# Two gather-and-sum stages and two transformer layers of a graph kernel as engine loops of five groups a round

**Trace summary.** One profiled execution on the slowest core, in us unless ns is written; L12 is line 12 of the kernel. 1 busy time (PEld: TensorE's weight loads), 2 busy tenths in 40 slices (PEclk: granted clock), 3 DMA queues, 4 the chain that ended last, 5 costly groups with the idle time before them and its releaser, 6 DMA issues.

```text
span 2986.6 us, 42134 instructions
## 1 busy us (share of the span) xinstructions
PE 1965.5 (66%) x10220; PEld 1713.7 (57%) x10220; DVE 1643.9 (55%) x5782; ACT 891.8 (30%) x2543; POOL 2129.1 (71%) x2168
## 2 busy tenths in 40 slices
PE   2677778885333333313998567888887577777785
PEld 1355556554333333312887457777887477777784
DVE  9988887775322222257555245545544744455445
ACT  0044445554000000001011234444443444444441
POOL 3777677777777777778777777777775377777771
PEclk9999999999555555555555757767666777777765
DMA  2000000001322222220000144444445344444432
GB/s 86 2 4 5 4 5 5 5 5 47 98 76 80 77 77 80 77 30 1 2 2 2 45 126 128 128 131 128 129 129 98 95 128 128 132 128 128 128 118 31
DMA packets 127587, 211.06 MB, mean 71 GB/s; under 512 B 59466, under 2 KB 70412, under 8 KB 126988
## 3 DMA queue, kind: packets, MB, share of 16 engines
q0 software_dynamic: 82944, 146.87, 18.3%
q1 hardware_dynamic: 44428, 61.51, 6.9%
HBM read 193.75 MB, written 14.47 MB: 70 GB/s over the span
## 4 chain that ended last, share of the span: by engine, by line
POOL 44%; issue 17%; DVE 16%; PE 10%; DMA 8%; ACT 4%; POOLq 0%; ACTq 0%; DVEq 0%; SPq 0%
POOL kv L801 13%; POOL arena L1157 12%; POOL grouped_d L598 11%; POOL kv L1157 9%; DMA arena<-kv_d,S 5%; PE PS L534 4%; DVE arena L386 4%; DMA kv<-kv_d,S 3%; PE PS L507 2%; PE PS L489 2%; DVE work L1177 1%; DVE work L1194 1%; DVE red L1182 1%; ACT arena L556 1%; PE PS L530 1%
## 5 line engine op out<-in xcount | busy, mean ns | idle before, releaser
L1157 POOL DMA_INDIRECT arena<-kv_d,S x528 | 516.2, 978 | 160.9 <-issue 151.2
L598 POOL DMA_INDIRECT grouped_d<-pay,rows x416 | 432.1, 1039 | 170.0 <-issue 131.5
L1259 PE MATMUL PS<-work,R 128*128 128x128 f32 x1760 | 526.6, 396 | 26.2 <-DVE work L1194 24.9
L801 POOL DMA_INDIRECT kv<-kv_d,S x440 | 424.3, 964 | 139.6 <-issue 132.6
L1249 PE MATMUL PS<-arena,work 128*128 x1760 | 364.5, 372 | 224.9 <-DVE work L1177 205.0
L589 POOL DMA_INDIRECT sorted_d<-S,rows x416 | 404.0, 971 | 148.4 <-issue 132.0
L1157 POOL DMA_INDIRECT kv<-kv_d,S x352 | 345.5, 982 | 175.5 <-issue 100.3
L1249 PEld LDWEIGHTS PS<-arena,work 128*128 128x128 f32 x1760 | 312.8, 266 | 239.5 <-issue 239.3
L881 PE MATMUL PS<-R,work 128*128 x880 | 216.0, 427 | 338.2 <-DVE work L843 337.0
L1259 PEld LDWEIGHTS PS<-work,R 128*128 128x128 f32 x1760 | 378.0, 265 | 41.7 <-issue 41.3
L881 PEld LDWEIGHTS PS<-R,work 128*128 128x128 f32 x880 | 195.9, 328 | 358.6 <-issue 358.6
(11 more groups left out here) (253 smaller groups left out, 2962.8 us busy)
## 6 DMA issues: line engine op xcount, KB each, us to landing
work<-segT_d SPq DMA_DIRECT2D x165, 256.0 KB, 3.4
kv<-kv_d,S POOLq DMA_INDIRECT x792, 2.7
arena<-kv_d,S POOLq DMA_INDIRECT x528, 2.8
grouped_d<-pay,rows POOLq DMA_INDIRECT x416
sorted_d<-S,rows POOLq DMA_INDIRECT x416
kv_d<-arena SPq DMA_DIRECT2D x12, 512.0 KB, 2.9
sorted_d<-S SPq DMA_DIRECT2D x1, 2200.0 KB, 8.0
S<-sorted_d SPq DMA_DIRECT2D x1, 2200.0 KB, 8.9
```

Of the source, the lines that this page charges most:

```text
L598: gp.indirect_dma_start(out=grouped_d, out_offset=bass.IndirectOffsetOnAxis(ap=rows1[0:n, t:t + 1], axis=0), in_=pay1[0:n, t, :], in_offse ...
L801: gp.indirect_dma_start(out=kv[:, g % SLOTS, j, 0:2 * D0], out_offset=None, in_=kv0_d, in_offset=bass.IndirectOffsetOnAxis(ap=S0[:, t, 1:2 ...
L1157: gp.indirect_dma_start(out=ring[s][:, j, :], out_offset=None, in_=kv1_d[l], in_offset=bass.IndirectOffsetOnAxis(ap=S1[:, t, 1:2], axis=0) ...
L1259: nc.tensor.matmul(PS[:, ds(blocks[g % 3][j] * DM, DM)], R[:, s, j, :], vw[:, n % 3, j, :], start=False, stop=True, skip_group_check=True)
```

**Old kernel.**

| what | value |
|---|---|
| median of three runs | 2986.92 us (2986.56 to 2988.29) |
| the profiled execution, its time | 2988.44 us |
| the profiled execution, its span | 2986.6 us |
| busy: TensorE matmuls, VectorE, ScalarE, GpSimd | 1965.5, 1643.9, 891.8, 2129.1 us |
| chain that ended last: GpSimd, issue, VectorE, TensorE, DMA | 44%, 17%, 16%, 10%, 8% |
| GpSimd's first and last gather of the first layer loop | 1730.45 and 2293.60 us |
| its first gather of the second layer loop | 2358.86 us |

**Computes.**

```python
h = relu(layernorm(x))
q, k, v = h @ Wq + bq, h @ Wk + bk, h @ Wv + bv              # 8 heads of 8
logits = sum(q[dst] * k[src], head) * 8 ** -0.5 + edge_attr
attn = segment_softmax(logits, dst)
x = x + segment_sum(v[src] * attn, dst) @ Wo + bo
emb = relu(layernorm(x)) @ W_P + W_P_b + W_pos               # 128 features
for l in range(2):                                            # rows = src, cols = dst
    q, k, v = emb[rows] @ qT[l], emb[cols] @ kT[l], emb[cols] @ vT[l]   # 4 heads of 32
    att = exp(clip(sum(q * k, head), -10, 10))
    att = att / (segment_sum(att, rows)[rows] + 1e-8)
    emb = layernorm(segment_sum(att * v, rows) + emb) * ln_scale[l] + ln_bias[l]
out = x + emb @ inv_w + inv_b
```

**Modification.** The gather stage and the sums stage of the first block and the per-group work of both layers become loops on VectorE, ScalarE and TensorE: the first and the last of 22 rounds of five groups are written out, the twenty between are one loop body, in which waits compare with registers and tiles are addressed by registers. Rings have five slots: the layers' gather ring goes from ten to five, the first block's from four to five, weighted values from three (layers) and two (first block) to five, the edge one-hot from four to five. The spread one-hot rows come in three transfers a round. The products of the logits have one buffer instead of two. Block numbers are read without range checks. TensorE's order in a layer is expansion of the next group, then sums of this one. GpSimd's and SyncE's programs stay unrolled. ScalarE's stages change in the same manner and are left out here.

```diff
-SLOTS = 4
-RING = 10
...
-BC = 8
+B = 5
+NT = NG // B
+TURN = (0, 1, 0, 1, 2)
+CHUNKS = ((0, 1), (2, 3), (4,))
...
-        more_kv = [take(TG, 2 * DM) for _ in range(RING - SLOTS)]
+        more_kv = [take(TG, 2 * DM) for _ in range(B - 4)]
+        vw = take(B, TG, DM)
 
         diff = work[:, 0:P]
         take = taker(work, 0)
-        RT = take(2, TG * P)
-        segb = take(4, BC * P, dt=bf16)
-        prod = take(2, TG, DM)
-        vw = take(3, TG, DM)
+        RT = take(3, TG * P)
+        segb = take(B * TG * P, dt=bf16)
+        prod = take(TG, DM)
         take = taker(work, 2 * TG * P)
         bwd = take(H0 + 1, T + 2)
-        take = taker(work, 2 * TG * P + 4 * BC * P // 2 + 2 * TG * DM)
-        vw0 = take(2, TG, VW0)
+        take = taker(work, 2 * TG * P)
+        vw0 = take(B, TG, VW0)
...
-            if value > 0:
+            if not isinstance(value, int) or value > 0:
                 eng.wait_ge(semaphore, value)
+
+        def rounds(eng, one_round):
+
+            one_round(0)
+            with eng.Fori(1, NT - 1) as i:
+                one_round(i)
+            one_round(NT - 1)
+
+        def chunk_of(k):
+            c = k // 2
+            return c, slice(2 * c * TG * P + (k % 2) * TG * P, 2 * c * TG * P + (k % 2 + 1) * TG * P)
+
+        def chunk_dma(sp, table, r, c, signal):
+            lo, hi = CHUNKS[c][0] * TG, (CHUNKS[c][-1] + 1) * TG
+            sp.dma_start(segb[:, lo * P:hi * P], table[r * B * TG + lo:r * B * TG + hi, :].rearrange("t e -> (t e)")
+                         .partition_broadcast(P)).then_inc(signal[c], 16)
+
+        def tiles_of(i, k):
+            return ds((i * B + k) * TG, TG)
...
-                since(gp, s_prod0, g - SLOTS + 1)
-                since(gp, s_vc, g - SLOTS + 1)
+                since(gp, s_prod0, g - B + 1)
+                since(gp, s_vc, g - B + 1)
...
+            def one_hot_t(i, k):
+                c, at = chunk_of(k % B)
+                if k % B == CHUNKS[c][0]:
+                    dve.wait_ge(s_segb0[c], (i + 1 + k // B) * 16)
+                since(dve, s_qe0, i * B + (k - 1))
+                nc.vector.tensor_scalar(RT[:, TURN[k % B], :], segb[:, at], node[:, 0:1], None,
                                         ALU.is_equal).then_inc(s_RT0, 1)
 
-            one_hot_t(0)
+            def logits(i, k):
+                dve.wait_ge(s_kv0[k], (i + 1) * (16 * TG))
+                dve.wait_ge(s_qe0, i * B + (k + 1))
+                nc.vector.tensor_tensor(prod[:, :, 0:D0], ring0[:, k, :, 0:D0],
+                                        banks[TURN[k]][:, 0:TG * D0].rearrange("p (j c) -> p j c", j=TG),
+                                        ALU.mult).then_inc(s_prod0, 1)
+                dve.wait_ge(s_prod0, i * B + (k + 1))
+                nc.vector.tensor_reduce(red[:, 0, :].rearrange("p (j h) -> p j h", j=TG),
+                                        prod[:, :, 0:D0].rearrange("p j (h d) -> p j h d", h=H0),
+                                        AX.X, ALU.add).then_inc(s_red0, 1)
+                dve.wait_ge(s_red0, i * B + (k + 1))
+                at = S0[:, tiles_of(i, k), 2:W0P]
+                nc.vector.scalar_tensor_tensor(
+                    at, red[:, 0, :].rearrange("p (j h) -> p j h", j=TG), (D0 // H0) ** -0.5, at,
+                    ALU.mult, ALU.add).then_inc(s_lg0, 1)
+                dve.wait_ge(s_lg0, i * B + (k + 1))
+
+            def one_round(i):
+                for k in range(B):
+                    if not (isinstance(i, int) and i == NT - 1 and k == B - 1):
+                        one_hot_t(i, k + 1)
+                    logits(i, k)
+
+            one_hot_t(0, 0)
+            rounds(dve, one_round)
             dve.wait_ge(s_span, 1)
             load_spans()
...
-        def load_tensor(table, g, most):
+
+        def load_tensor(table, i, k):
             _, got = nc.values_load_multi_w_load_instructions(
-                table[:, g * TG:(g + 1) * TG], min_val=0, max_val=most, engines=[mybir.EngineType.PE])
+                table[:, tiles_of(i, k)], engines=[mybir.EngineType.PE],
+                skip_runtime_bounds_check_because="block numbers are clamped to the last block on the vector engine")
             return got
...
-            for g in range(NG):
-                blocks = load_tensor(blk0, g, NB - 1)
-                pe.wait_ge(s_RT0, g + 1)
-                since(pe, s_prod0, g - 1)
-                for j in range(TG):
-                    done = nc.tensor.matmul(banks[g % 2][:, j * D0:(j + 1) * D0], RT[:, g % 2, j * P:(j + 1) * P],
-                                            table[:, ds(blocks[j] * D0, D0)], start=True, stop=True)
-                done.then_inc(s_qe0, 1)
+
+            def one_round(i):
+                for k in range(B):
+                    blocks = load_tensor(blk0, i, k)
+                    pe.wait_ge(s_RT0, i * B + (k + 1))
+                    since(pe, s_prod0, i * B + (k - 1))
+                    for j in range(TG):
+                        done = nc.tensor.matmul(banks[TURN[k]][:, j * D0:(j + 1) * D0],
+                                                RT[:, TURN[k], j * P:(j + 1) * P],
+                                                table[:, ds(blocks[j] * D0, D0)], start=True, stop=True)
+                    done.then_inc(s_qe0, 1)
+
+            rounds(pe, one_round)
...
         def b_tensor(pe):
             pe.wait_ge(s_clear0, 1)
-            for g in range(NG):
-                places = load_tensor(off0, g, 4 * 512 - VW0)
-                pe.wait_ge(s_R0, g + 1)
-                pe.wait_ge(s_vw0, g + 1)
-                pe.wait_ge(s_wb, g + 1)
-                for j in range(TG):
-                    done = nc.tensor.matmul(PS[:, ds(places[j], VW0)], R[:, g % SLOTS, j, :], vw0[:, g % 2, j, :],
-                                            start=False, stop=True, skip_group_check=True)
-                done.then_inc(s_sum0, 1)
+
+            def one_round(i):
+                for k in range(B):
+                    places = load_tensor(off0, i, k)
+                    pe.wait_ge(s_R0, i * B + (k + 1))
+                    pe.wait_ge(s_vw0, i * B + (k + 1))
+                    pe.wait_ge(s_wb, i * B + (k + 1))
+                    for j in range(TG):
+                        done = nc.tensor.matmul(PS[:, ds(places[j], VW0)], R[:, k, j, :], vw0[:, k, j, :],
+                                                start=False, stop=True, skip_group_check=True)
+                    done.then_inc(s_sum0, 1)
+
+            rounds(pe, one_round)
...
                 n = l * NG + g
-                s = n % RING
-                since(gp, s_vw1, n - RING + 1)
+                s = n % B
+                since(gp, s_vw1, n - B + 1)
...
         def c_vector(dve, l):
-            def one_hot_t(g):
-                n = l * NG + g
-                if g % (BC // TG) == 0:
-                    u = n // (BC // TG)
-                    dve.wait_ge(s_segb1[u % 4], 16 * (u // 4 + 1))
-                since(dve, s_qe1, n - 1)
-                at = (g % (BC // TG)) * TG * P
-                nc.vector.tensor_scalar(RT[:, g % 2, :], segb[:, (n // (BC // TG)) % 4, at:at + TG * P],
-                                        node[:, 0:1], None, ALU.is_equal).then_inc(s_RT1, 1)
-
-            def logits(g):
-                n = l * NG + g
-                s = n % RING
-                dve.wait_ge(s_kv1[s], 16 * TG * (n // RING + 1))
-                dve.wait_ge(s_qe1, n + 1)
-                nc.vector.tensor_tensor(prod[:, g % 2, :, :], ring[s][:, :, 0:DM],
+            def one_hot_t(i, k):
+                c, at = chunk_of(k % B)
+                if k % B == CHUNKS[c][0]:
+                    dve.wait_ge(s_segb1[c], (i + (l * NT + 1 + k // B)) * 16)
+                since(dve, s_qe1, i * B + (l * NG + k - 1))
+                nc.vector.tensor_scalar(RT[:, TURN[k % B], :], segb[:, at], node[:, 0:1], None,
+                                        ALU.is_equal).then_inc(s_RT1, 1)
+
+            def logits(i, k):
+                dve.wait_ge(s_kv1[k], (i + (l * NT + 1)) * (16 * TG))
+                dve.wait_ge(s_qe1, i * B + (l * NG + k + 1))
+                nc.vector.tensor_tensor(prod, ring[k][:, :, 0:DM],
                                         banks[7].rearrange("p (j c) -> p j c", j=TG),
                                         ALU.mult).then_inc(s_prod1, 1)
-                dve.wait_ge(s_prod1, n + 1)
-                since(dve, s_exp1, n - 1)
-                nc.vector.tensor_reduce(red[:, g % 2, 0:TG * H1].rearrange("p (j h) -> p j h", j=TG),
-                                        prod[:, g % 2, :, :].rearrange("p j (h d) -> p j h d", h=H1),
+                dve.wait_ge(s_prod1, i * B + (l * NG + k + 1))
+                since(dve, s_exp1, i * B + (l * NG + k - 1))
+                to = red[:, TURN[k], 0:TG * H1]
+                nc.vector.tensor_reduce(to.rearrange("p (j h) -> p j h", j=TG),
+                                        prod.rearrange("p j (h d) -> p j h d", h=H1),
```

(273 more changed lines are left out.)

5 lines of the change are left out of this document (1 added, 4 removed).

**Estimate beforehand.** A closed TensorE-VectorE cycle was to bound the layers: 2.07 + 2.47 + 3.41 = 7.95 us a group, 875 us a layer instead of 564, 620 us more for two, 3607 us; forecast 3590 us, range 3310 to 3720.

**Effect.** Run time went up by 31.1%.

| | before | after |
|---|---|---|
| median | 2987.65 us (8 runs beside it) | 3915.05 us (3913.09 to 3918.64, 8 runs) |
| ratio | | 1.3106, 95% interval 1.3092 to 1.3120 |
| first gather of the first layer loop | 1730.45 us | 1737.89 us |
| first gather of the second layer loop | 2358.86 us | 2828.38 us |

The kernel is 927 us slower. From first gather to first gather a layer takes 1090 us instead of 628, 462 us more, and twice that is all but the whole loss; the first block gives 7 us of it, as its sums stage takes longer (TensorE idles 92.8 us ahead of its matmuls there instead of 66.2).

A forecast was written before the change was run, and what follows sets the result against it.

The forecast's parts named there:

- GpSimd sets the pace in the layers before, and five slots only make it wait earlier: Both layers: GpSimd's gathers take 5.13 us a group, 564 us a layer; five slots instead of ten cost nothing more.
- The order closes a cycle of 7.95 us a group at the lower clock, 3607 us in all: Both layers: expansion, logits, weighing and sums follow one another, 875 us a layer instead of 564, 620 us more for two.
- Two terms: Layer cycle at the lower clock: TensorE's sums at 3.41 us and its expansion at 2.07 us a group.
- the mix of before (3324 us): Both layers: TensorE's work 4.19 us a group plus 2.47 us makes 6.66 us, 733 us a layer, 3324 us in all.
- the lower clock (3607 us): Both layers: TensorE at the lower clock throughout, 7.95 us a group, 875 us a layer, 3607 us in all.
- The lean: Layers: the slower end was favoured, as the sums stage stood at the lower clock and the cycle leaves TensorE idle between bursts.
- Register arithmetic for waits and addresses may add a few tenths of a microsecond per group: Loops: register work for waits and addresses might add a few tenths of a microsecond per group.
- dropped range checks may give as much back: Block number reads: leaving out range checks might save as much as register arithmetic adds, a few tenths of a microsecond per group.
- Time won in the first block's sums stage would be lost in waiting: First block's sums stage: it runs beside GpSimd's scatters, so time won should be lost waiting for them; no size given.

**Why the prediction was right in kind and too low.**

The main cause of the measured 927 us is TensorE's new order in the two layers. It sums a group directly behind the expansion of the next one, while VectorE weighs that group only after the logits of the next; so expansion, logits, weighing and sums of neighbouring groups follow one another in a closed cycle that no ring can stretch. That order alone, put into the kernel before, gave 3611.69 us, 623 us more. The second cause is the reading of block numbers without a declared range, 241 us: the change with the range put back took 3674.54 us instead of 3915.05. With both order and range put back, and the loops and the rings of five kept, the kernel took 2990.06 us beside 2988.84 us before.

Point by point:

- *GpSimd sets the pace in the layers before, and five slots only make it wait earlier.* Right. With order and reading as before, five slots hold 314 gathers in 400 us, beside 312 with ten.
- *The order closes a cycle of 7.95 us a group at the lower clock, 3607 us in all.* Right, and of the right size: with the order alone the cycle was 8.06 us and the kernel took 3611.69 us. Two terms were off and nearly made up for each other: the sums took 3.57 us instead of 3.41, the expansion 1.93 instead of 2.07.
- *The clock: between the mix of before (3324 us) and the lower clock (3607 us), leaning to the latter.* The lean was right, but the likeliest time was set at 3590, a little below the lower-clock sum; the rows show the lower clock throughout, 0.50 in the first layer, where 0.71 had been. The Trainium skill tells in "TensorE: Matmul & The Clock Gate", section "HAM oscillation — how this bites in real kernels", of a kernel in which the wait for DMA between bursts of matmuls throttled the engine anew, so that each burst started cold. This trace agrees in part: in the change TensorE waits 2.8 us for VectorE in a group, and 0.71 fell to 0.50. But the first block's sums stage in the kernel before stood at 0.50 too, with TensorE busy for 110 of 120 us, so that these waits are what lowered the clock is not shown.
- *"Register arithmetic for waits and addresses may add a few tenths of a microsecond per group; dropped range checks may give as much back."* This is the step that failed: the two terms were set off against each other, so that they stood in the sum with nothing, and the second has the other sign. A group took 9.42 us, not 7.95, and the change took 303 us more than the kernel with the new order alone. Waits and branches of the loops were small: written out, the change took 3870.73 us, 44 us less, which is 0.2 us a group. The dropped checks gave nothing back but cost 241 us, 1.1 us a group. In the trace of the change the handover from the weighing to the sums is 0.54 us, the sums take 3.73 us, a gap of 0.57 us lies ahead of the expansion, which takes 2.13 us, and the group takes 9.21 us within a round. With the range put back these were 0.24 us, 3.58 us, no gap, 1.93 us and 7.99 us.
- *Time won in the first block's sums stage would be lost in waiting.* Nothing was won there: the first layer's gathers began at 1737.89 us, 7 us later. The loops cost this: with all rounds written out they began at 1730.98 us, as before (1730.45).

The parts add up along one path: the order alone, put into the kernel before, 623 us; from there to the change written out with its ranges (3648.15 us) 36 us; the loops 26 us (3674.54 less 3648.15); the missing ranges 241 us. The first and the last two are shown by runs that differ in this alone. That the 36 us are the double read of block numbers at the start of a round is worked out from a gap of 0.86 us in that kernel's chain, 42 times; the double read was not taken away by itself. The parts depend on each other: with the order of before, the missing ranges cost 283 us (3273.03 less 2990.06).

**What to carry to other kernels.**

When a software pipeline is rewritten as a loop, check how many groups lie between a stage and its consumer on each engine: one step less on one engine can close a cycle through another, and the cost of the group becomes the sum of the stages instead of the longest. A ring cannot mend that.

**What the runs showed of the hardware that was not expected.**

TensorE can be busier and slower. With the old order and the missing ranges TensorE was busy for 343 us in 400, in part because each matmul took longer (those of the weighted values 484 ns in the mean, instead of 388), and its granted clock was 0.51; with the ranges back it was busy for 310 us, over more matmuls, at 0.71. The first of the two:

```profile
1800.00:2200.00 400.00, 343.20 (x1476) 333.51 (x1476) 156.25 (x306) 133.68 (x371) 234.22 (x248) 0.51 0.35 102
```

In the first, gaps of 0.57 us of register work, which never counts as busy, lay in each group of 6.16 us. The range is the only edit between the two kernels, so it decides the clock here, but that it does so by these gaps is not shown: the clock was not varied by itself, and with the new order it was 0.50 without the ranges and with them.

Loops over rounds of five groups were nearly free: 26 us of 3675 in the closed cycle, about 5 of them in the first block, and nothing that can be measured where GpSimd is the pace (2990.06 us beside 2988.84).
